# Merged V copy, earlier last adder round, and a normalization moved from VectorE to ScalarE in a transformer layer

**Profiler page.** The page is one execution under the profiler, slowest core; times in us unless marked ns, Lnnn a source line. Parts: engine busy times, 40 slices in busy tenths (PEclk is TensorE's granted clock), DMA queues, the critical chain, the costliest instruction groups (busy, mean ns, idle before and its releaser), DMA issues.

```text
span 2748.5 us, 26781 instructions; the slowest of 8 cores (2741.0 to 2748.5 us)
## 1 busy us (share of the span) xinstructions
PE 2343.6 (85%) x10701; PEld 1064.6 (39%) x10912; DVE 648.8 (24%) x760; ACT 586.4 (21%) x677; POOL 157.7 (6%) x269
## 2 busy tenths in 40 slices
PE   1999788877888778775999999999999999999950
PEld 1444333333333333333444444444444444444420
DVE  5602433333333434457000000000000001011020
ACT  5513333433443334221000000000000001011021
POOL 0000000000000000000000000000000010110101
PEclk9999899988999888887999999999999999999985
DMA  6541001010010104333444444444444454545588
GB/s 179 144 100 31 16 16 23 16 23 16 16 23 16 24 8 77 77 109 98 69 76 74 77 76 76 76 77 77 76 77 77 69 77 69 77 69 77 70 130 153
DMA packets 67624, 186.35 MB, mean 68 GB/s; under 512 B 4912, under 2 KB 37680, under 8 KB 62256
## 3 DMA queue, kind: packets, MB, share of 16 engines
q0 software_dynamic: 64048, 159.47, 35.1%
q1 hardware_dynamic: 3456, 25.17, 3.0%
HBM read 302.12 MB, written 25.17 MB: 119 GB/s over the span
## 4 chain that ended last, share of the span: by engine, by line
PE 78%; DVE 11%; DMA 4%; issue 3%; another core or an unknown queue 2%; ACT 1%; DVEq 0%; POOL 0%; ACTq 0%; POOLq 0%
PE ps L354 17%; PE ps L653 16%; PE ps L665 16%; PE ps L712 15%; PE ps L448 4%; PE ps L307 4%; DVE afp L525 4%; PE ps L426 3%; DMA x2s<-afp 2%; DVE afp L194 1%; DMA out<-afp 1%; DVE abf L398 1%; DVE afp L582 1%; DVE afp L590 1%
## 5 line engine op out<-in xcount | busy, mean ns | idle before, releaser
L354 PE MATMUL ps<-abf 128*128 128x512 bf16 x2020 | 489.8, 398 | 75.1 <-DVE afp L525 72.3
L712 PE MATMUL ps<-abf 128*128 128x512 bf16 x2007 | 447.7, 383 | 16.6 <-DVE abf L736 8.6
L653 PE MATMUL ps<-abf 128*128 128x512 bf16 x2007 | 452.1, 381 | 5.7 <-DVE abf L633 3.6
L665 PE MATMUL ps<-abf 128*128 128x512 bf16 x2007 | 449.8, 379 | 2.2
L354 PEld LDWEIGHTS ps<-abf 128*128 128x128 bf16 x2048 | 206.9, 102 | 348.6 <-issue 128.3
L435 ACT ACTIVATE abf<-ps,afp 128x1024 bf16<-128x1024 f32 x256 | 270.8, 1110 | 242.8 <-PE ps L426 136.9
L712 PEld LDWEIGHTS ps<-abf 128*128 128x128 bf16 x2048 | 201.3, 99 | 262.9 <-issue 27.4
L653 PEld LDWEIGHTS ps<-abf 128*128 128x128 bf16 x2048 | 200.8, 98 | 246.7 <-issue 6.6
L665 PEld LDWEIGHTS ps<-abf 128*128 128x128 bf16 x2048 | 200.1, 98 | 241.9
L681 DVE TENSOR_TENSOR abf<-afp,ps 128x1024 bf16<-128x1024 f32 x64 | 78.2, 1222 | 810.0 <-PE ps L665 810.0
L676 ACT ACTIVATE afp<-ps 128x1024 f32<-128x1024 f32 x64 | 65.5, 1024 | 804.4 <-PE ps L653 804.3
(11 more groups left out here) (78 smaller groups left out, 990.3 us busy)
## 6 DMA issues: line engine op xcount, KB each, us to landing
abf<-wg POOLq DMA_DIRECT2D x64, 512.0 KB, 5.1
abf<-wu POOLq DMA_DIRECT2D x64, 512.0 KB, 5.1
abf<-wd POOLq DMA_DIRECT2D x64, 512.0 KB, 5.5
afp<-xb SPq DMA_DIRECT2D x24, 1024.0 KB, 6.4
abf<-wq POOLq DMA_DIRECT2D x16, 512.0 KB, 7.0
abf<-wk POOLq DMA_DIRECT2D x16, 512.0 KB, 5.2
abf<-wv POOLq DMA_DIRECT2D x16, 512.0 KB, 5.2
abf<-wo POOLq DMA_DIRECT2D x4, 2048.0 KB, 35.1
```

Source lines behind the costliest of these rows:

```text
L354: op("t", lambda e, slot=slot, kc=kc, g=g, bank=bank: e.matmul(Pv(bank * 512, [(1, 512)]), Bv(W3 + slot * 2048 + kc * 128, [(1, 128)]), Bv ...
L653: op("t", lambda e, slot=slot_g, kc=kc, half=half, gb=gb: e.matmul(Pv(gb * 512 + half * 512, [(1, 512)]), Bv(W3 + slot * 2048 + kc * 128, ...
L665: op("t", lambda e, slot=slot_u, kc=kc, half=half, ub=ub: e.matmul(Pv(ub * 512 + half * 512, [(1, 512)]), Bv(W3 + slot * 2048 + kc * 128, ...
L712: op("t", lambda e, hc=hc, qc=qc, i=i, base=base, j=j: e.matmul(Pv(qc * 512, [(1, 512)]), Bv(GMAP[hc] + qc * 128, [(1, 128)]), Bv(base + i ...
```

**Starting point.**

| what | before |
|---|---|
| median of 3 runs (lowest to highest) | 3029.41 us (2759.84 to 3115.51) |
| the profiled execution: its time, and its span | 2750.03 us, 2748.5 us |
| TensorE matmul busy in the span | 2343.6 us (85%) |
| VectorE, ScalarE busy | 648.8 us, 586.4 us |
| K and V projection (L354): busy, idle just before it, and of that released by the reciprocal (L525) | 489.8 us, 75.1 us, 72.3 us in 14 waits |
| reciprocal (L525): busy | 104.9 us in 16 |
| mean granted TensorE clock, 600 to 700 us (attention) and 1300 to 2000 us (FFN) | 0.86, 1.00 |

**Task.**

```python
def _layernorm(x, eps=1e-5):
    return (x - mean(x)) / sqrt(var(x) + eps)

def attn(x):
    q = (x @ w_q.T).reshape(B, S, H, Hd)   # k and v alike
    scores = einsum('bqhd,bkhd->bhqk', q, k) / sqrt(Hd)
    o = einsum('bhqk,bkhd->bqhd', softmax(scores), v).reshape(B, S, D)
    return o @ w_o.T

def ffn(x):
    return einsum('bsh,dh->bsd', silu(x @ w_gate.T) * (x @ w_up.T), w_down)

x = x + _layernorm(attn(_layernorm(x)))
x = x + _layernorm(ffn(_layernorm(x)))
```

**Modification.** Three things change. The two copies of the transposed V (1024 columns each) become one of 2048 columns, and the next head's first scores wait for it. The last tree round of a head is put ahead of this copy in VectorE's list. The normalization that makes the FFN input of a chunk moves from one VectorE instruction to a tiny one on VectorE (the bias, minus mean times reciprocal deviation) and a ScalarE activation with bias and scale; the same semaphore `vD` now counts the latter.

```diff
--- before.py
+++ after.py
@@ -391,13 +391,12 @@
             vt_mm[(h, r)] = (tVt, tVt.n)
 
     def emit_vt_copies(h):
-        for r in range(2):
-            w("v", vt_mm[(h, r)])
-            if h >= 1 and r == 0:
-                w("v", tRd, 4 * h)
-            op("v", lambda e, r=r: e.tensor_copy(
-                Bv(VTM + r * 1024, [(1, 1024)]),
-                Pv(r * 1024, [(1, 1024)])), (vVt, 1))
+        w("v", vt_mm[(h, 1)])
+        if h >= 1:
+            w("v", tRd, 4 * h)
+        op("v", lambda e: e.tensor_copy(
+            Bv(VTM, [(1, 2048)]),
+            Pv(0, [(1, 2048)])), (vVt, 2))
 
     emit_wkv(0)
     for g in range(4):
@@ -416,7 +415,7 @@
             pair = tc % 2
             if tc == 0:
                 w("t", kv_evac[("K", h, 3)])
-                w("t", vVt, 2 * h + 1)
+                w("t", vVt, 2 * h + 2)
             elif tc == 1:
                 w("t", vVt, 2 * h + 2)
             else:
@@ -500,15 +499,13 @@
             emit_scores_tc(4 * r + 2)
             emit_scores_tc(4 * r + 3)
             emit_filler(h, 2 * r + 1)
-            if r < 3:
-                emit_tree_round(r)
+            emit_tree_round(r)
         emit_pv_round(3)
         if h + 2 < H:
             emit_wkv(h + 2)
         if h + 1 < H:
             emit_vt(h + 1)
             emit_vt_copies(h + 1)
-        emit_tree_round(3)
         w("t", vsm, 4 * h + 4)
         if h + 1 < H:
             w("t", kv_evac[("V", h + 1, 3)])
@@ -602,10 +599,14 @@
         if qc == 0:
             marks["Dln3"] = {e: len(l) for e, l in ops.items()}
         w("v", vI, vI.n)
-        op("v", lambda e, qc=qc, par3=par3, M3=M3, RS3=RS3: e.tensor_scalar(
+        op("v", lambda e, par3=par3, M3=M3, RS3=RS3: e.tensor_scalar(
+            stat(par3, 7), stat(par3, M3),
+            stat(par3, RS3), -1.0, ALU.mult, ALU.mult), (vI, 1))
+        w("s", vI, vI.n)
+        op("s", lambda e, qc=qc, par3=par3, RS3=RS3: e.activation(
             Bv(QF + qc * 2048, [(1, 2048)]),
             Fv(T1, [(1, 2048)]),
-            stat(par3, M3), stat(par3, RS3), ALU.subtract, ALU.mult), (vD, 1))
+            AF.Identity, bias=stat(par3, 7), scale=stat(par3, RS3)), (vD, 1))
         w("g", vD, qc + 1)
         op("g", lambda e, qc=qc: e.dma_start(
             x2sa[qc * 128:(qc + 1) * 128, :],
```

**Predicted.** VectorE, not TensorE, was taken to bound the kernel at a head's end; 56 us gained less 9 lost is 47, which from 2750 to 2760 us gives about 2707 us, range 2685 to 2740.

**Outcome.** The edit saved 1.7% of the run time.

| | before | after |
|---|---|---|
| median of 10 runs (lowest) | 2759.90 us (2751.46) | 2709.45 us (2701.19) |
| ratio, 95% interval | | 0.9829 [0.9800, 0.9857] |
| profiled execution: span | 2748.5 us | 2700.3 us |
| first to last reciprocal of the heads | 276.3 to 1108.1 us | 273.5 to 1050.6 us |
| last reciprocal to first FFN weight load | 196.5 us (to 1304.6) | 206.6 us (to 1257.2) |

In some executions of either kernel one die ran at a lower clock, and the ratio leaves these out, so that the base is about 2755 us and not the first median of 3029.41 us. The kernel became 1.7% faster, 47 us. By the spans, 57.5 us were won up to the last reciprocal (1108.1 less 1050.6), 10.1 us were lost in the output projection, and the FFN stayed. These rows are of the slowest core, which was core 6 before and core 3 after.

A forecast was written before the change was run, and what follows sets the result against it.

The forecast's parts named there:

- 56 won in the attention: Heads' ends: fourteen heads wait there for K's projection, one more gains about 3 us in its scores; together 56 us.
- 9 lost in the output projection: Output projection, cycle from `vD` through the store of the sum to the next L582: over eight chunks 9 us lost.
- the prediction had 3.8: Head's end, V transposes to K's projection: K starts near 678.1 instead of 681.89, 3.8 us earlier.
- The merged copy: Head's end, VectorE's copy of the transposed V: one copy takes about 2.3 us, where two took 2.35.
- the scores wait longer for the copy: Head's end: scores that wait for the whole copy lie in the shadow of the 6.56 us reciprocal.
- 1.2 us per chunk: Output projection: `vD` comes after a tiny VectorE instruction, a handover and a ScalarE pass, about 1.2 us later.
- the ScalarE pass: Output projection, FFN input normalization: a pass near 1.9 us on ScalarE, in place of 1.35 on VectorE.
- VectorE, which was relieved: Output projection: VectorE's freed time buys nothing, because it waits for the store.
- The clock: Head's end: the low clock after the idle time should stay about as it is.
- its way to a slower kernel: Heads' ends: early round delays copy equally, K's projection at low clock 1.5 us more in 14 heads; about 2781 us.

**Why the prediction was right.**

The prediction was 2707 us and the measurement 2709.45 us; by the ratio 47 us were won, as the sum said: 56 won in the attention less 9 lost in the output projection. Both terms came out near their size, so the total is not right by luck.

- **The main cause.** At the end of a head VectorE's chain sets the time: it copies the transposed V, takes the reciprocal of the softmax denominator, and only then may TensorE start its next K projection. The last tree round (four instructions that add up the denominator, 2.87 us from start to end) stood in this chain, though its inputs were there earlier and VectorE was idle. Moved ahead of the copy, it runs in the idle time. With this move alone the kernel took 2683.44 us against 2749.62, 65 us less. The stretch from the end of the V transposes to K's projection fell from 13.02 to 8.69 us, 4.33 us in each of 15 heads, 65 us. With all three edits it is 9.08 us, 3.94 less than before, where the prediction had 3.8.
- **That this chain decides, and not TensorE's own speed.** 1.48 us of needless adds ahead of the reciprocal made this stretch 1.39 us longer in each of 15 heads and the kernel after 21 us slower by the ratios. The prediction's 56 us for the attention with all its edits came out as 57.5 us at the start of the last reciprocal on the slowest cores, and as 55.9 us in the median of the eight cores.
- **The merged copy.** The prediction gave it no cost or gain of its own: two copies took 2.35 us, and it put the one at about 2.3 (2.29 measured). This was the step that was mis-sized. Alone the merged copy cost 10 us (2759.76 against 2749.62). Two copies start when half of the transposes are done and end 2.08 us after the last of them (670.95 less 668.87). One copy must wait for all, and ends 2.46 us after them (644.44 less 641.98). The prediction's sum did not suffer, because it took the chain with the late copy; what it missed is that keeping the two copies would have been better. Of the 10 us, 0.38 in 15 heads are 5.7 us; most of the rest was measured behind K's start and ahead of the first head, and why it takes longer there was not tested. That the scores wait longer for the copy (35.6 us in total) costs nothing at the end of a head, as predicted: they end 5.4 us before K's projection may start.
- **The normalization.** The prediction said that moving it to ScalarE costs 1.2 us per chunk and 9 us in all. Alone the move cost 8 us (2757.09 against 2749.62). A VectorE pass of 1.35 us became a tiny instruction, a handover and a ScalarE pass of 2.09 us: from the small reciprocal to the end of the normalization 1.62 us became 2.67. The prediction took the ScalarE pass from another one over 2048 columns (1.91 us), 0.18 us too short. The store of the sum and the matmuls two chunks on both wait for the semaphore that the normalization sets, and VectorE, which was relieved, waits for the store: 45.3 us in 7 waits, where it had 28.5 in 6. The Trainium skill, in "ScalarE: Activation LUTs", section "Rules for kernel authors", says to put multiplications and additions on VectorE rather than ScalarE; this case's 1.35 against 2.09 us for the same 2048 columns agrees.
- **The three parts add up.** By the ratios, 0.9762, 1.0038 and 1.0030 make 0.9830 when they are summed as differences from 1 (-0.0238 + 0.0038 + 0.0030); the kernel with all three measured 0.9829.
- **The clock.** The prediction let it stay as it is, and its way to a slower kernel had K's projection at the low clock for 1.5 us more in 14 heads. That did not happen: from the start of K's projection to the end of the next transposes it took 43.89 us before and 43.80 after, in the mean of 14 heads. The granted clock did change ahead of that. In the stretches before and during the reciprocal and in K's first matmuls it was 0.77, 0.50 and 0.76 before, and 1.00, 0.71 and 0.72 after:

```profile
668.00:674.00 6.00, 0.87 (x16) 0.73 (x15) 4.94 (x6) 0.00 (x0) 0.00 (x0) 0.77 0.54 87
674.00:682.00 8.00, 2.46 (x6) 0.85 (x8) 6.71 (x2) 2.12 (x2) 0.00 (x0) 0.50 0.00 0
682.00:688.00 6.00, 6.00 (x22) 2.38 (x21) 1.07 (x1) 0.94 (x2) 0.00 (x0) 0.76 0.01 3
```

```profile
641.00:645.00 4.00, 1.82 (x21) 1.14 (x20) 2.85 (x2) 0.00 (x0) 0.00 (x0) 1.00 0.66 113
645.00:651.00 6.00, 0.62 (x3) 0.10 (x1) 5.91 (x1) 2.12 (x2) 0.00 (x0) 0.71 0.06 12
651.00:657.00 6.00, 5.94 (x20) 2.34 (x21) 1.23 (x1) 0.59 (x2) 0.00 (x0) 0.72 0.01 3
```

These rows (columns: window, length, then busy time and instructions of PE, PEld, DVE, ACT, POOL, then the granted clock, DMA share and GB/s; the kernel before first) show that TensorE now stays at full clock, 2.4 GHz, until the scores are issued, and that the clock falls only in the wait for the reciprocal; before, it fell already in the wait for the tree round and was at 0.50, the 1.2 GHz level, through the whole reciprocal. The matmul with ones, which spreads the denominator, gains from this (median 379 ns against 632), but it no longer lies on the path. K's first sixteen matmuls still begin at the low level: 5.25 us in this head, where sixteen take 3.62 us when the clock is full. The Trainium skill, in "TensorE: Matmul & The Clock Gate", section "What's actually happening", names these two levels and says that the clock falls to the lower one when the array has been idle; both traces agree.

**What to carry to other kernels.**

When an engine's program order puts work whose inputs are ready behind a wait for something later, move it ahead of that wait; this pays even if the engine is busy only 24% of the time, as VectorE is here. Look for what follows the wait in a serial chain, and count the chain per repetition (here 4.33 us in 15 heads) rather than the engine's busy time. Before merging two instructions check whether the first overlapped its producer, and before relieving an engine check that it is not waiting for something else anyway: here the one cost 10 us and the other 8, and without both the kernel was at 2683.44 us.

**What the runs showed of the hardware.**

How long the first sixteen matmuls of K's projection take after their wait for the reciprocal varies from head to head in a regular way, though that idle stretch has the same length each time. In the kernel after with 1.48 us of added work ahead of the reciprocal they took the same in three heads in a row:

```profile
663.04 6.12 PE L354 MATMUL ps<-abf 128*128 128x512 bf16 x16 [6.84 <-DVE afp L530]
717.65 6.12 PE L354 MATMUL ps<-abf 128*128 128x512 bf16 x16 [6.84 <-DVE afp L530]
772.26 6.12 PE L354 MATMUL ps<-abf 128*128 128x512 bf16 x16 [6.84 <-DVE afp L530]
```

In the kernel after they took turns between 5.25 and 6.37 us behind 5.44 us of idle time:

```profile
651.06 5.25 PE L354 MATMUL ps<-abf 128*128 128x512 bf16 x16 [5.44 <-DVE afp L522]
703.40 6.37 PE L354 MATMUL ps<-abf 128*128 128x512 bf16 x16 [5.44 <-DVE afp L522]
756.87 5.25 PE L354 MATMUL ps<-abf 128*128 128x512 bf16 x16 [5.44 <-DVE afp L522]
```

And in the kernel before, behind 5.17 us, they took 5.08, 6.02 and 6.54 us in turn:

```profile
511.23 5.08 PE L354 MATMUL ps<-abf 128*128 128x512 bf16 x16 [5.17 <-DVE afp L525]
567.34 6.02 PE L354 MATMUL ps<-abf 128*128 128x512 bf16 x16 [5.17 <-DVE afp L525]
624.31 6.54 PE L354 MATMUL ps<-abf 128*128 128x512 bf16 x16 [5.17 <-DVE afp L525]
```

What sets the turn was not tested. Between the start of K's projection and the end of the next transposes only these sixteen matmuls differ from head to head: without them the stretch is 38.01 to 38.02 us in the heads shown (44.14 less 6.12 with the added work, 43.27 less 5.25 and 44.39 less 6.37 after, 43.09 less 5.08, 44.04 less 6.02 and 44.56 less 6.54 before). So a change of the chain by itself shifts the rest of the head by some tenths of a us: the delay ahead of the reciprocal added 1.39 us to the chain and 0.28 us here.

So one head's end does not tell what the low clock costs; several heads are needed. Against 3.62 us at full clock the price is 1.6 to 2.8 us in each head of the kernel after. No run here took that price away.
